# A graph kernel's edge passes: groups gathered once, one-hots kept in DRAM, node sums in PSUM

## The diff under test

Each group is gathered once per pass, into a ring of 16 groups; a table of register words in SBUF tells every engine which slot, PSUM bank and window a pair has. GpSimd signals the arrival of groups, SyncE turns that into one signal per pair. The convolution's edge pass also stores every pair's one-hots and their transposes as bytes in DRAM; the attention passes load and widen them on ScalarE in place of building and transposing them. Each head's values get a column of ones in the table, so that the weight sums come with the values (33 columns per head). A window's sum stays in one of two PSUM banks while its pairs go by; ScalarE copies the bank to the window's rows after each pair and TensorE clears the other bank with a matmul of zeros. VectorE weighs five heads and ScalarE three, into a tile of their own. The attention passes have 440 slots for pairs. Index preparation makes the tables; the index words are no longer stored in DRAM. The core of the diff:

```diff
--- before.py
+++ after.py
-PASS_LANDED = 32 * ROUNDS
+GRING = 16
+GATHER_TURNS = GROUPS // (2 * GRING)
+GATHER_TAIL = GROUPS - 2 * GRING * GATHER_TURNS
+ARRIVE_LAG = 3
+EDGE_PAIRS = 440
...
-ROW = 2 * D
-SLOT = ROW + HEADS
-UROW = D + HEADS
+UHEAD = HD + 1
+UROW = HEADS * UHEAD
+SLOT = D + UROW
+SPAN = 2 * SLOT
...
+def gather_groups(nc, pool, g, passes, idx, stage, staged, arrived, users, fetch):
+    def take(i, half, count):
+        r = 2 * i + half
+        nc.gpsimd.tensor_copy(stage[:, half, 0:2 * count],
+                              idx[:, bass.ds(GRING * r, count), :].rearrange("p g j -> p (g j)")).then_inc(staged, 1)
+        need_apart(pool, staged, r + 1)
+    def pass_on(i, half, k):
+        slot, turn = (k - ARRIVE_LAG) % GRING, 2 * i + half + (k - ARRIVE_LAG) // GRING
+        per_pass = 32 * (2 * GATHER_TURNS + (slot < GATHER_TAIL))
+        pool.wait_ge(g.landed[slot], passes * per_pass + (32 * turn + 32))
+        pool.sem_inc(arrived, 1)
+    def turn(i, half, count=GRING):
+        first = isinstance(i, int) and i == 0 and half == 0
+        take(i, half, count)
+        for k in range(count):
+            if not first or k >= ARRIVE_LAG:
+                pass_on(i, half, k)
+            if not first:
+                last = pool.value_load(g.tab[96:97, bass.ds(GRING * (2 * i + half - 1) + k + AT_GROUP, 1)],
+                                       min_val=1, max_val=PAIRS)
+                for used in users:
+                    pool.wait_ge(used, last)
+                pool.nop(nofuse=True)
+            for j in range(2):
+                fetch(k, j, stage[:, half, 2 * k + j:2 * k + j + 1])
+    turn(0, 0)
+    turn(0, 1)
+    with pool.Fori(1, GATHER_TURNS) as i:
+        turn(i, 0)
+        turn(i, 1)
+    turn(GATHER_TURNS, 0, GATHER_TAIL)
+    for k in range(GATHER_TAIL, GATHER_TAIL + ARRIVE_LAG):
+        pass_on(GATHER_TURNS, 0, k)
+def arrive(sp, g, n, arrived, pair_in):
+    upto = sp.value_load(g.tab[96:97, bass.ds(n + AT_PAIR, 1)], min_val=1, max_val=GROUPS)
+    sp.wait_ge(arrived, upto)
+    sp.sem_inc(pair_in, 1)
...
@@ in gcn_edges @@
+                gather_groups(nc, pool, g, 0, g.idx_x, stage, staged, arrived, (summed,), fetch)
...
-                        need(act, summed, n - RING + 1)
+                        need(act, hot_turned, n - RING + 1)
                         act.wait_ge(dist_ready, n + 1)
                         act.activation(hot[:, k], dist[:, k % 2], ACT.Relu, bias=1.0, scale=-1.0).then_inc(hot_ready, 1)
+                        if u == 0:
+                            need(act, hot8_stored[b], 16 * i)
+                        act.activation(hot8[:, b, u, :], dist[:, k % 2].rearrange("p j n -> p (j n)"), ACT.Relu,
+                                       bias=1.0, scale=-1.0).then_inc(hot8_made, 1)
+                        if u == 0 and not (isinstance(i, int) and 2 * i + b == 0):
...
+                        need(t, hot_t8_made, n - 1)
+                        for j in range(2):
+                            tr = t.transpose(g.ps[:, TURN_BANK + k % 2, j * P:(j + 1) * P], hot[:, k, j, :], g.ident[:])
+                        tr.then_inc(hot_turned, 1)
...
+                        v.wait_ge(hot_turned, n + 1)
+                        if u == 0:
+                            need(v, hot_t8_stored[b], 16 * i)
+                        v.tensor_copy(hot_t8[:, b, u, :], g.ps[:, TURN_BANK + k % 2, 0:GROUP]).then_inc(hot_t8_made, 1)
...
@@ constants of attention_edges @@
-LAG_COPY = 1
-LAG_SCORE = 2
-LAG_WEIGH = 13
-LAG_SUM = 14
-LAG_ADD = 15
-SPLIT = 6
-
-SOFT_TURN, SOFT_CROSS, SOFT_OUT, SOFT_WEIGHTS, SOFT_RESCALE = 2, 3, 4, 5, 7
+LAG_Q = 1
+LAG_SCORE = 3
+LAG_WEIGH = 14
+LAG_SUM = 15
+LAG_EVAC = 16
+LAG_RESCALE = 16
+SPLIT = 5
+WRING = 4
+SUM_BANK = 4
...
@@ in attention_edges, gpsimd @@
-                def gather(i):
-                    for k in range(RING):
-                        b, u = divmod(k, BLOCK)
-                        if u == 0:
-                            need_apart(pool, idx_in[b], 16 * i + 16)
-                        need_apart(pool, summed, RING * i + k - RING + 1)
-                        for j in range(2):
-                            nc.gpsimd.indirect_dma_start(
-                                kv[:, 2 * k + j, 0:ROW], None, g.tab_d.rearrange("t n c -> (t n) c"),
-                                bass.IndirectOffsetOnAxis(idx[:, b, 2 * u + j:2 * u + j + 1], 0)).then_inc(landed[k], 16)
-                gather(0)
-                with pool.Fori(1, ROUNDS) as i:
-                    gather(i)
+                def fetch(k, j, index):
+                    nc.gpsimd.indirect_dma_start(
+                        kv[:, (2 * k + j) * SLOT:(2 * k + j + 1) * SLOT], None, g.tab_d.rearrange("t n c -> (t n) c"),
+                        bass.IndirectOffsetOnAxis(index, 0)).then_inc(g.landed[k], 16)
+                gather_groups(nc, pool, g, layer + 1, g.idx_kv, stage, staged, arrived, (weighed, weighed_too), fetch)
...
@@ in attention_edges, scalar @@
+                def emit(k, at, i, words):
+                    words[:] = block_words(64, ACT_ENGINE, i, k) or words
+                    u = k % BLOCK

                     if now := at(0):
                         n, slot, turn = now
-                        b, u = divmod(slot, BLOCK)
+                        b = slot // BLOCK
                         if u == 0:
-                            act.wait_ge(rec_in[b], 16 * turn + 16)
-                        for j in range(2):
-                            d = act.activation(dist[:, slot % 2, j, :], g.iota[:], ACT.Abs,
-                                               bias=rec[:, b, REC_PLACE + 2 * u + j:REC_PLACE + 2 * u + j + 1])
-                        d.then_inc(dist_ready, 1)
-
-                    if now := at(LAG_COPY):
+                            act.wait_ge(hot_t_in[b], 16 * turn + 16)
+                        need(act, q_ready, n - 1)
+                        act.copy(hot_t[:, slot % 2].rearrange("p j e -> p (j e)"), hot_t8[:, b, u, :]).then_inc(t_cast, 1)
+
+                    if now := at(LAG_EVAC):
                         n, slot, turn = now
-                        act.wait_ge(turned, n + 1)
-                        need(act, q_ready, n - 1)
-                        act.copy(hot_t[:, slot % 2].rearrange("p j e -> p (j e)"),
-                                 ps[:, TURN_BANK + slot % 2, 0:GROUP]).then_inc(copied, 1)
-                    if now := at(0):
-                        n, slot, turn = now
-                        need(act, summed, n - RING + 1)
-                        act.wait_ge(dist_ready, n + 1)
-                        act.activation(hot[:, slot], dist[:, slot % 2], ACT.Relu, bias=1.0, scale=-1.0).then_inc(hot_ready, 1)
+                        act.wait_ge(summed, n + 1)
+                        act.copy(g.sums[:, bass.ds(words[16 + u], UROW)], flat[:, bass.ds(words[8 + u], UROW)]).then_inc(evacuated, 1)

                     if blk := soft_block(i, k, SOFT_WEIGHTS):
                         b, par = blk
                         act.wait_ge(lowered, b + 1)
-                        need(act, rescaled, b - 1)
+                        need(act, rescaled, b - 2)
                         act.activation(fade[:, par, :], ps[:, SOFT_BANK + par, FADE_AT], ACT.Exp).then_inc(faded, 1)
-                        act.activation(kv[:, TILES * par:TILES * (par + 1), ROW:SLOT],
-                                       ps[:, SOFT_BANK + par, LESS].rearrange("p (t h) -> p t h", h=HEADS),
+                        need(act, weighed, BLOCK * (b - 1))
+                        act.activation(weight[:, par], ps[:, SOFT_BANK + par, LESS].rearrange("p (t h) -> p t h", h=HEADS),
                                        ACT.Exp).then_inc(weights_ready, 1)

                     if now := at(LAG_WEIGH):
                         n, slot, turn = now
-                        if slot % BLOCK == 0:
-                            act.wait_ge(weights_ready, 2 * turn + slot // BLOCK + 1)
+                        par, w = divmod(slot, BLOCK)
+                        if w == 0:
+                            act.wait_ge(weights_ready, 2 * turn + par + 1)
+                        need(act, summed, n - WRING + 1)
+                        fetched = kv[:, bass.ds(words[u], SPAN)]
                         for j in range(2):
                             for h in range(SPLIT, HEADS):
-                                values = kv[:, 2 * slot + j, D + h * HD:D + (h + 1) * HD]
-                                d = act.activation(values, values, ACT.Copy,
-                                                   scale=kv[:, 2 * slot + j, ROW + h:ROW + h + 1])
+                                d = act.activation(wv[:, slot % WRING, j, h * UHEAD:(h + 1) * UHEAD],
+                                                   fetched[:, j * SLOT + D + h * UHEAD:j * SLOT + D + (h + 1) * UHEAD], ACT.Copy,
+                                                   scale=weight[:, par, 2 * w + j, h:h + 1])
```

(114 more changed lines are left out.)

333 lines of the change are left out of this document (199 added, 134 removed).

## The program it belongs to

```python
# the convolution
msgs = h[src] * norm[:, None]
out = segment_sum(msgs, dst, num_segments=N)
# each of the three attention layers (8 heads of 32)
kt = typed_transform(K[src], W_E[l], edge_type)
scores = sum(Q[dst] * kt, axis=-1) / scale * mu[l].T[edge_type]
m = segment_max(scores, dst, num_segments=N)
e = exp(scores - m[dst])
s = segment_sum(e, dst, num_segments=N)
w = e / (s[dst] + 1e-10)
agg = segment_sum(V[src] * w[..., None], dst, num_segments=N)
```

## The kernel as it stood

| what | value |
|---|---|
| median of 3 runs | 8766.25 us |
| the profiled execution: its own time | 8750.18 us |
| the profiled execution: its span in the trace | 8748.4 us |
| TensorE busy | 6241.6 us (71%) |
| VectorE busy | 5297.7 us (61%) |
| GpSimd busy | 4505.2 us (51%) |
| ScalarE busy | 4096.0 us (47%) |
| mean granted TensorE clock | 0.852 of full speed |
| DMA, mean over the span | 129 GB/s |

### One profiled run, no edit

How to read it: one execution, slowest core, us unless ns; L and a number is a source line. 1 busy time by engine, 2 the same in 40 slices (tenths; PEclk the granted TensorE clock), 3 DMA queues, 4 the chain that set the end, 5 groups by cost and what they waited for, 6 DMA issues and landing times. The chain is left out here.

```text
span 8748.4 us, 143325 instructions
## 1 busy us (share of the span) xinstructions
PE 6241.6 (71%) x27722; PEld 4887.8 (56%) x27723; DVE 5297.7 (61%) x13864; ACT 4096.0 (47%) x14030; POOL 4505.2 (51%) x4206
## 2 busy tenths in 40 slices
PE   2455555586777777898777777779877777777990
PEld 1233333474555555688655555558775555555780
DVE  7222222455777776775476767767547677777677
ACT  4233333134666666323466666642236566665222
POOL 8466666344555555333455555543355555554234
PEclk9666666787899988999788989899989898988995
DMA  2333333465555555213655555530175555555012
GB/s 83 84 99 98 98 96 99 100 221 168 160 163 163 163 161 155 66 31 125 204 158 155 162 155 163 159 105 29 45 246 160 155 163 158 164 160 137 28 30 93
DMA packets 609938, 1129.14 MB, mean 129 GB/s; under 512 B 147822, under 2 KB 408245, under 8 KB 609717
## 3 DMA queue, kind: packets, MB, share of 16 engines
q0 software_dynamic: 258048, 822.31, 33.5%
q1 hardware_dynamic: 303433, 265.79, 9.9%
q10 hardware_dynamic: 48364, 39.97, 1.5%
HBM read 949.13 MB, written 185.03 MB: 130 GB/s over the span
## 5 line engine op out<-in xcount | busy, mean ns | idle before, releaser
L1240 POOL DMA_INDIRECT at_kv<-kv_table,at_idx x2688 | 2643.5, 983 | 2135.4 <-PE ps L1351 955.6
L1314 PE MATMUL ps<-sums,at_hot_t 128*128 x5376 | 1712.3, 447 | 1014.7 <-ACT at_hot_t L1266 725.6
L1314 PEld LDWEIGHTS ps<-sums,at_hot_t 128*128 128x128 f32 x5376 | 1081.4, 217 | 1540.2 <-issue 1393.7
L1351 PE MATMUL ps<-at_kv,at_hot 128*128 128x264 f32 x5376 | 1606.1, 426 | 8.4 <-DVE sums L1451 7.9
L1266 ACT COPY at_hot_t<-ps 128x256 f32<-128x256 f32 x1344 | 499.4, 372 | 1691.9 <-remote 959.6
L1290 ACT ACTIVATE at_kv<-at_kv 128x32 f32<-128x32 f32 x5376 | 1267.9, 309 | 5.4
L1376 DVE TENSOR_TENSOR at_kv<-ps,at_kv 128x512 f32<-128x512 f32 x1344 | 923.2, 687 | 553.2 <-remote 279.5
L620 PE MATMUL ps<-gc_rows,gc_hot 128*128 128x256 f32 x1792 | 692.9, 542 | 690.1 <-DVE sums L708 315.2
L582 POOL DMA_INDIRECT gc_rows<-x_scaled,gc_idx x896 | 847.9, 946 | 559.4 <-issue 249.3
L1351 PEld LDWEIGHTS ps<-at_kv,at_hot 128*128 128x128 f32 x5376 | 1031.3, 213 | 135.7 <-issue 17.3
L620 PEld LDWEIGHTS ps<-gc_rows,gc_hot 128*128 128x128 f32 x1792 | 453.7, 272 | 907.8 <-issue 516.1
(11 more groups left out here) (242 smaller groups left out, 7947.0 us busy)
## 6 DMA issues: line engine op xcount, KB each, us to landing
kv_table<-pj_k SPq DMA_DIRECT2D x150, 384.0 KB, 2.7
kv_table<-pj_v SPq DMA_DIRECT2D x150, 384.0 KB, 3.5
at_kv<-kv_table,at_idx POOLq DMA_INDIRECT x2688
at_rec<-block_records SPq DMA_DIRECT2D x168, 234.0 KB
pj_x<-x_state ACTq DMA_DIRECT2D x150, 128.0 KB, 2.5
an_x<-x_state SPq DMA_DIRECT2D x75, 256.0 KB, 2.8
x_state<-an_out SPq DMA_DIRECT2D x75, 256.0 KB, 2.2
gc_rows<-x_scaled,gc_idx POOLq DMA_INDIRECT x896
```

The source lines that it names most:

```text
L1240: nc.gpsimd.indirect_dma_start(kv[:, 2 * k + j, 0:ROW], None, g.tab_d.rearrange("t n c -> (t n) c"), bass.IndirectOffsetOnAxis(idx[:, b, 2 ...
L1314: mm = t.matmul(ps[:, Q_BANK + slot % 2, j * D:(j + 1) * D], hot_t[:, slot % 2, j, :], q_rows, start=True, stop=True)
L1351: mm = t.matmul(ps[:, SUM_BANK + slot % 2, 0:UROW], hot[:, slot, j, :], kv[:, 2 * slot + j, D:SLOT], start=j == 0, stop=j == 1)
```

## Timing with the edit

The kernel now needs 1.9% more time.

The changed kernel takes 8940.3 us (median of 8 runs, 8919.95 to 8951.63), the kernel before 8765.22 us beside it: ratio 1.0194, 95% interval 1.0177 to 1.0211. It is slower.

A forecast was written before the change was run, and what follows sets the result against it. The prediction took GpSimd's gathers as the fullest stream before the change, and ScalarE beside GpSimd as the limit after it, at 3.15 us per step. It summed 8766 - 402 - 121 + 25 = 8270 us, range 7850 to 8800 us.

The forecast's parts named there:

- The gathers hold the attention passes before the change: Attention passes before the change: GpSimd's gathers are its fullest stream, 2.6 us of 3.39 us per pair.
- Groups gathered once relieve this: Edge passes: 391 groups gathered in place of 448 pairs, no wait for index loads, a slot freed one step earlier.
- GpSimd's register load for each group hides behind the gather before: GpSimd in the edge passes: most of the added load per group (1.1 us on VectorE) hides; 3.15 us per group.
- the way to the slower side: Four edge passes: exposed register load, 4.0 us per group, 6260 us for 5910, 9115 in all; chance of slower 0.17.
- The sign: Whole kernel: slower by over 0.3% was given a chance of 0.17, faster by over 0.3% a chance of 0.80.
- The convolution's pass wins 121 us, and index preparation loses 25: First edge pass becomes 391 x 3.15 = 1232 us, 121 us less; index preparation may add 25 us.
- ScalarE pays 2.5 us per pair and two register loads in 16 pairs, and a step takes 3.15 us: Attention passes: ScalarE's three copies and six weighings take 2.5 us; it becomes the limit beside GpSimd, 3.15 us per step.
- the bubble at the loop's end: ScalarE, attention passes: loop-end idle seen as "remote" is kept, about 102 us in some ten turns, 0.6 us per pair.
- the 402 foreseen: Three attention passes: 440 x 3.15 = 1386 us each, 134 us less per pass, 402 us for three.

## Afterwards

### Why the prediction was wrong

The forecast was 8270 us, and 8940.3 us came. **The main cause is addressing by registers on ScalarE, TensorE and VectorE.** Their register words, which an engine loads from the table in SBUF and uses as addresses, bring loads, register operations and range checks into its stream. With constants in place of these words, and the engines' own work, waits and gathers as they were, the changed kernel took 8263.55 us, 0.9457 of the kernel before where it had taken 1.0194: the words cost some 221 us in each attention pass (1708 less 1487), 664 us in all (646 by the ratios). Not all of them are new: the kernel before had words on TensorE and VectorE, and none on ScalarE. The forecast's time is, within some 20 us, that of the change without any. That closeness is in part luck, as the last two points below show.

Point by point:

- *The gathers hold the attention passes before the change.* Right. With one of each two gathers left out the kernel before fell to 0.8666 of its time, and VectorE was busy in 763 of 800 us, up from 574. Whether it is GpSimd's own time, as the forecast had it, or the traffic of the gathers isn't separated by this. The granted clock of TensorE rose with it, from a mean of 0.91 to 1.00 (2.4 GHz), so a part of this gain may be the clock's.
- *Groups gathered once relieve this.* Right in direction, as far as the runs show. What halving the gathers gives fell from 423 to 238 us per pass with the change (390 to 231 by the ratios), but the engines' own pace without that hold had become slower as well, so the fall isn't all relief. With constants for the words a pass took 118 us less than before the change; how much of that is the gathers and how much the transposes or the index loads that went was not tested.
- *GpSimd's register load for each group hides behind the gather before.* Right: the load took 0.29 us in the median, where 1.1 us was assumed, and the way to the slower side that the forecast named, this load exposed at 4.0 us per group, didn't come. GpSimd waits longer now, but for ScalarE's weighing (109.8 us of 560) and by issue (158.2 us, 79.6 before), which isn't explained. The sign was named, the engine wasn't.
- *The convolution's pass wins 121 us, and index preparation loses 25.* The convolution won 90 us, and index preparation won 23 where a loss was forecast. That the sum comes near (113 against 96) is luck: the two errors offset each other.
- *ScalarE pays 2.5 us per pair and two register loads in 16 pairs, and a step takes 3.15 us.* This is the step that failed. The words were priced as loads only, on ScalarE and GpSimd; on TensorE and VectorE they stood at nothing. Besides, the step's own terms, 2.5 us, 0.14 for the loads and 0.6 for the bubble at the loop's end, add up to some 3.25 us and not 3.15, which would have made the forecast about 8400 us. The bubble was misread, too: of the 26 waits put down to "remote" in 2400 to 2960 us before the change, two lie within 3 us of the loop's branch, about one comes in each block of 8 pairs, and the branch itself took 0.19 us. What the trace shows in place of the words' price: 2.7 us per pair on ScalarE at best, 9240 register operations and 7920 checks at the weighing's line alone, weighings of 1.39 us stretched to 3.4 us where this register work stands, and on each of the three engines a load of 24 words in 1.5 to 1.62 us once in 8 pairs. A step took 3.73 us. Without the words it took 3.29 us, and the three passes won 354 us ((1605 less 1487) x 3) of the 402 foreseen.

Of the 221 us per pass, 79 are ScalarE's range checks and the register work that goes with them: with the ranges of its words declared in the program, so that no checks are made, and nothing else changed, the kernel took 8700.44 us, 0.9922 of the kernel before. That alone turns the change from 1.9% slower to 0.8% faster. The other 142 us are the loads of words, the rest of the register work, and what these meet; an estimate for TensorE's loads is 57 a pass (171 in three) x 1.62 = 92 us, against 29 x 1.11 = 32 us in the kernel before. This division wasn't isolated.

What it was not, as far as the runs show: the weighing that ScalarE took over. With the ranges declared and half of the gathers left out, moving one head back to VectorE left the time as it was (7844.67 and 7849.87 us), though VectorE's longer weighing could hide a gain there.

What it costs that ScalarE's loop is fetched anew in each turn (490 fetch packets after, 56 before) stays open. With the ranges declared the loop was still fetched anew, so the 240 us that this brought aren't the fetches. With eleven idle waits per pair in place of the checks, at the length of the changed kernel, 63 of the 240 us were lost again, some of that perhaps to the waits themselves. With half of the gathers left out and the ranges declared, the head moved to VectorE made the loop short enough not to be fetched anew, and the time stayed as it was. The Trainium skill, page "Runtime: NRT & Kernel Launch", section "Instruction fetch mechanics", says that a taken branch to a target outside the instruction window makes the engine wait for a fetch. This trace agrees, with the fetch packets above: from the loop's branch to ScalarE's next instruction it takes 2.89 us (median of 75) after the change, and 0.19 us before it (median of 81).

### What to carry to other kernels

A register word as an address costs on every engine that reads it, in its own stream: a load, register operations for each operand that uses it, and a check where the range isn't declared. Count them per pair for the engines near the limit, and declare the range of the word so that no checks are made. Before believing that a change moves work off an engine, compare the executed instructions of the two programs (143325 and 191386 here) with those of the engines' own work (87545 and 86234); a difference that large points to a cost that no group of busy time shows, only "issue". And when a wait is removed, ask what pace the engines have without it: one run with the suspected transfers halved gives that, in the kernel before and after.

### What the runs showed of the hardware that was not expected

- Register operations and checks, 46 and 18 ns in the median, took some 0.7 us each in bursts: in 2100 to 2900 us of the changed kernel 150 of ScalarE's lasted over 0.3 us each, 97.5 us of the 800 together, and 30 of TensorE's, 20 us. With the ranges declared ScalarE had 2.9 us of them and TensorE 55.7; with half of the gathers left out ScalarE had 1.4 us, TensorE none and SyncE 9.2; with constants for words ScalarE and TensorE had none, and SyncE, whose register work stays, had 76.5 (34.2 in the changed kernel). In the kernel before, VectorE had 24.7 us of them. GpSimd, whose register work stays in all these runs, had none in this stretch. So such stalls come mostly while the gathers run at full number and strike several engines with register work, not all; what they share wasn't found.
- A loop of 308 instructions on ScalarE was still fetched anew in each turn (3.16 us in the median from the branch to the next instruction, 474 fetch packets in the run), one of 244 was not (0.19 us, 108 packets).
- A load of 24 words from the table in SBUF took 1.5 to 1.62 us, 62 to 68 ns per word. The Trainium skill, page "Runtime: NRT & Kernel Launch", section "Instruction fetch mechanics", has about 200 ns per register, also in bulk; the page describes loads from HBM, and no run here shows one.
